# A graph layer in which half of a block's one-hot expansion moves into the block's own round

## The chip, the cores and the metric

One core of a Trainium2 chip runs the kernel. The metric is the device time of one execution in microseconds. Engines are named as the profile does: PE (TensorE, the matmuls; PEld is its weight load), DVE (VectorE), ACT (ScalarE), POOL (GpSimd), SP (SyncE, which only issues DMAs here).

## The reference

A graph of N = 12500 nodes of D = 128 features and M = 200000 edges sorted by target. Cut to what is computed:

```
h = relu(layernorm(x));  Q = h W_Q^T;  K = h W_K^T
score[e] = (Q[dst[e]] . K[src[e]]) / sqrt(128) * exp(-edge_weight[e])
per target: keep the 16 highest scores, alpha = softmax over the kept ones
agg[v] = sum over kept edges e into v of alpha[e] * (h[src[e]] W_msg^T)
out = x + relu(h W_self^T + agg)
```

## The kernel before

**Blocks and tiles.** The 12500 targets are B = 100 blocks of 125 nodes. The edges of a block lie in T = 18 tiles of 128 edges (16 for most blocks; tiles 16 and 17 only where the block has so many edges). For each tile POOL gathers the 128 source rows h[src] by an indirect DMA into `Et` (`gather`, L615); seven blocks' worth of buffers exist (`NE`), named E, Z and X in the profile (buffers 0 and 1 are E, 2 and 3 are Z, 4 to 6 are X).

**Scores.** With A = W_Q^T W_K the score of an edge is (h A)[dst] . h[src]. PE makes G = h A for the block's 125 nodes (`turn`, `project`); ACT and DVE split G into three bf16 parts (`split`, `split_rest`, `rest_of_g`). `nodes_of` on DVE makes the one-hot matrix O (nodes by edges, bf16) from the targets' numbers. `expand(b, g)` on PE multiplies each tile's O with the three parts of G, so that PSUM holds G[dst] for each edge, in five groups of tiles (4, 4, 4, 2, 4): three banks `pG`, half of `pS`, and `pT`. DVE multiplies each group with the gathered rows (`scores`, L876, steps s0 to s4), and sums each tile's rows (L881, r0 for 8 tiles and r1 for 10).

**The turned one-hot.** `turn_nodes(b, g)` on PE multiplies O with an identity matrix `identb`, which gives O transposed (edges by nodes) in the bank `pT`, in five groups of 4, 4, 4, 4, 2 tiles; ACT copies each group into OT (`turned_nodes`, L1106). All five use the one bank, one after the other.

**Selection.** `spread_scores` (L902, L905, step D) puts scores into slots, `scatter_scores` on PE (L1274) sums them with OT into a matrix nodes by slots, `choose` on DVE (L916 to L944; Sl is L922, the last step is Vl) finds the 16th highest score of a node, `gather_weights` on PE (L1254) brings thresholds back to the edges, and `weights` on DVE ends in step w (L955).

**Aggregate.** ACT scales OT by w, tile by tile (`shares_of`, L1138, 18 instructions). PE multiplies with the gathered rows (`aggregate`, L1267, 36 matmuls), ACT copies the result (`mixed`, L1125 Os, L1126 Us), PE and DVE finish (`output`, `finish`).

**Rounds.** Each engine has its instructions in one written order; semaphores named by step (`Line`) tie them. All engines run through rounds b = 0 to 101. Round b holds the products and scores of block b, the selection and aggregate of block b-1, the output of block b-2, and the expansion and turning for block b+1. On PE the order of a round is: turn(b+2), T0, Gx0 of block b+1, project(b+2), T1, Gx1, output(b-2), T2, Gx2, T3, gather_weights(b-1), T4, [wait for D(b)] Gx3, scatter_scores(b), prep_a(b+6), Gx4, aggregate(b-1). In round 99 aggregate(98) stands ahead of scatter_scores(99). DVE runs s0, s1, s2 first, then takes turns between the rest of the scores, `choose(b-1)` and `prep_meta(b+5)` (the indices and the matrix D01, L774). In rounds 0 and 1 ACT also norms the raw gathered tiles of the next blocks (`raw_apply`, L1085).

**POOL.** POOL does nothing but gathers, each behind waits in its own order. One of them ties it to the rounds (L629 to L633; LEAD_AT 79, LEAD_LESS 34, SURE 16):

```
lead = max(0, LEAD_AT - b * LEAD_LESS // 10)
a, u = divmod(b * SURE + t - lead, SURE)
if u == 6:
    AU.wait(eng, a - 3, "U")
```

So gather step t of block b, counted back by a lead that shrinks from 79 steps to none at block 24, waits for step U (the copy Us) of block a-3.

Of the kernel before, what the change touches and what calls it, by code (L numbers as in the profile page):

```python
# [27 lines left out]
def gnn_kernel(nc, x, src, dst, ew, w_self, w_msg, w_q, w_k, out):  # L28
    f32, i32, bf16, i16 = mybir.dt.float32, mybir.dt.int32, mybir.dt.bfloat16, mybir.dt.int16
# [18 lines left out]
    GG = [4, 4, 4, 2, 4]  # L48
    GQ = [4, 4, 4, 4, 2]
# [23 lines left out]
    with ctx:  # L73
        def sb(name, shape, dt=f32):
            return ctx.enter_context(nc.sbuf_tensor(name, shape, dt))

        def pb(name):
            return ctx.enter_context(nc.psum_tensor(name, [128, 512], f32))

        def sem(name):  # L80
            return ctx.enter_context(nc.semaphore(name))
# [6 lines left out]
        identb = sb("identb", [128, 128], bf16)  # L88
# [52 lines left out]
        G3 = [sb(f"G3{q}", [128, 3, 128], bf16) for q in range(2)]  # L141
# [69 lines left out]
        pG = [pb(f"pG{g}") for g in range(3)]  # L211
# [5 lines left out]
        pT = pb("pT")  # L217

        def gx(g):
            return pG[g][:, :] if g < 3 else pS[:, 256:512] if g == 3 else pT[:, :]  # L220
# [30 lines left out]
        VM = Line(sem("VM"), [f"s{g}" for g in range(5)] + ["r0", "r1", "sd", "sh", "sr", "sm", "sl", "sw", "D"])  # L251
# [5 lines left out]
        PG = Line(sem("PG"), ["Gx0", "Gx1", "Gx2", "Gx3"])  # L257
        PX = Line(sem("PX"), ["Gx4"])
        PT = Line(sem("PT"), [f"T{g}" for g in range(5)])
# [9 lines left out]
        AT = Line(sem("AT"), [f"T{g}" for g in range(5)])  # L269
# [3 lines left out]

        g0 = [sum(GG[:g]) for g in range(5)]
        q0 = [sum(GQ[:g]) for g in range(5)]
# [407 lines left out]
        def _(eng):  # L683
# [10 lines left out]
            VS.mark(eng.tensor_scalar(identb[:, :], iota[:, :], pidx[:, 0:1], None, ALU.is_equal), "identb")  # L694
# [165 lines left out]
            def scores(b):  # L860
                if b < RAW:
                    AS.wait(eng, f"raw{b}")
                for g in range(5):
                    if g == 0:
                        eng.wait_ge(s_er, b + 1)
                    for t in range(max(g0[g], 0 if b == 0 else 2), min(g0[g] + GG[g], SURE)):
                        if t != 1:
                            landed(eng, b, t)
                    if g < 4:
                        PG.wait(eng, b, f"Gx{g}")  # L870
                    else:
                        PX.wait(eng, b, "Gx4")
                    c0, n = g0[g] * 128, GG[g] * 128
                    if g == 3:
                        PS_.wait(eng, b - 1, "Sc")
                    yield VM.mark(eng.tensor_tensor(junk[:, c0:c0 + n], Et[b % NE][:, c0:c0 + n], gx(g)[:, 0:n], ALU.mult), b, f"s{g}")  # L876
                t = 0
                for k in range(2):
                    n = RED[k]
                    VM.wait(eng, b, "s1" if k == 0 else "s4")  # L880
                    yield VM.mark(eng.tensor_reduce(s[:, t:t + n], junk[:, t * 128:(t + n) * 128].rearrange("p (t d) -> p t d", d=128),  # L881
                                                    AX.X, ALU.add), b, f"r{k}")
                    t += n
# [131 lines left out]
        def _(eng):  # L1015
# [77 lines left out]
            def split(b):  # L1093
                q = b % 2
                eng.wait_ge(PB.sem, PB.at(b, "G"))
                PG.wait(eng, b - 2, "Gx3")
                PX.wait(eng, b - 2, "Gx4")
                AB.mark(eng.activation(G3[q][0:NB, 0, :], pB[0:NB, :], ACT.Copy), b, "Gh")

            def split_rest(b):  # L1100
                VB.wait(eng, b, "Gr")
                AB.mark(eng.activation(G3[b % 2][0:NB, 1, :], Gr[0:NB, :], ACT.Copy), b, "Gm")

            def turned_nodes(b, g):
                eng.wait_ge(PT.sem, PT.at(b, f"T{g}"))
                AT.mark(eng.activation(OT[b % 3][:, q0[g]:q0[g] + GQ[g], :].rearrange("p t n -> p (t n)"),  # L1106
                                       pT[:, 0:GQ[g] * 128], ACT.Copy), b, f"T{g}")

# [41 lines left out]
            for g in range(5):  # L1150
                turned_nodes(0, g)
# [44 lines left out]
        def _(eng):  # L1196
# [29 lines left out]

            def expand(b, g):
                for k in range(GG[g]):
                    t = g0[g] + k
                    for i in range(3):  # L1230
                        last = eng.matmul(gx(g)[:, k * 128:(k + 1) * 128], lhsT=O[b % 3][0:NB, t * 128:(t + 1) * 128],  # L1231
                                          rhs=G3[b % 2][0:NB, i, :], start=(i == 0), stop=(i == 2))
                return last

            def turn_nodes(b, g):
                if g == 0:
                    VM.wait(eng, b - 1, "s4")
                else:
                    AT.wait(eng, b, f"T{g - 1}")
                for k in range(GQ[g]):  # L1240
                    t = q0[g] + k
                    last = eng.matmul(pT[:, k * 128:(k + 1) * 128], lhsT=O[b % 3][0:NB, t * 128:(t + 1) * 128],  # L1242
                                      rhs=identb[0:NB, :], start=True, stop=True)
                PT.mark(last, b, f"T{g}")
# [46 lines left out]
            for g in range(4):  # L1291
                PG.mark(expand(0, g), 0, f"Gx{g}")
            for g in range(5):
                turn_nodes(0, g)
            AT.wait(eng, 0, "T4")
            PX.mark(expand(0, 4), 0, "Gx4")
# [66 lines left out]
```

## Time and profile before

| | |
|---|---|
| median of 3 runs | 2013.98 us (2013.44 to 2015.44) |
| the profiled execution | 2014.03 us |
| its span, first to last instruction | 2011.8 us |
| mean granted clock of PE | 0.867 of full speed |
| busy: PE, DVE, ACT, POOL | 1403.0, 1487.9, 1074.5, 1491.9 us |

The span is what the trace covers; the execution's time is 2.2 us more. In the trace's order of time a row has its start and its length in us; rows of one kind that follow one another are merged, with their count behind an x. Brackets give the idle time of the engine ahead of the row and what ended it.

### The profile page before, as it was taken

To read this page: it belongs to the slowest core of one execution; us is meant where nothing else is said; L and a number is where in the kernel's file an instruction comes from. 1 tells how busy PE (TensorE), PEld (TensorE's weight loads), DVE (VectorE), ACT (ScalarE), POOL (GpSimd) and SP (SyncE) were. 2 spreads that over 40 slices of the span, in tenths; PEclk is the share of its full clock that TensorE was granted. 3 is DMA by queue.
4 is the path that set the end of the run, shared out by engine and by line. 5 is a ranking of instruction groups with operands and counts; after the bars stand their busy time and mean duration, and the time that the engine had idled before them with its cause. 6 is when DMAs were issued, how large, how long until landed. Compare 5 with 4: busy or idle time off the path is not lost. (4 is left out here: it accounts for less than half of the span.)

```text
span 2011.8 us, 45575 instructions
## 1 busy us (share of the span) xinstructions
PE 1403.0 (70%) x15219; PEld 1289.3 (64%) x15220; DVE 1487.9 (74%) x5024; ACT 1074.5 (53%) x3376; POOL 1491.9 (74%) x1577
## 2 busy tenths in 40 slices
PE   1157888777767777676777767677767767677776
PEld 0157888766666666666667666666766766666665
DVE  6668999777677767767676777767777776767766
ACT  2767676554545545454554545455454545555453
POOL 7777777777777777777777777777777777777773
PEclk9968989888888898888888888888888888898888
DMA  8933333333333333333323333333333333333321
GB/s 232 281 95 88 115 106 116 102 89 99 102 86 102 88 100 94 95 102 84 103 86 102 89 99 100 88 102 88 100 96 92 97 91 101 86 102 89 97 74 33
DMA packets 120604, 205.86 MB, mean 102 GB/s; under 512 B 32268, under 2 KB 75922, under 8 KB 120172
## 3 DMA queue, kind: packets, MB, share of 16 engines
q0 software_dynamic: 50112, 102.80, 20.1%
q1 hardware_dynamic: 69627, 97.27, 14.9%
q8 instruction: 121, 1.98, 0.4%
q10 hardware_dynamic: 626, 2.84, 0.4%
q14 instruction: 118, 0.97, 0.2%
HBM read 186.34 MB, written 16.44 MB: 101 GB/s over the span
## 5 line engine op out<-in xcount | busy, mean ns | idle before, releaser
L615 POOL DMA_INDIRECT X<-H_table,idx x662 | 627.3, 948 | 202.7 <-issue 198.7
L1138 ACT ACTIVATE X<-OT,w 128x125 f32<-128x125 bf16 x1792 | 530.0, 386 | 30.8 <-DVE w L955 30.8
L615 POOL DMA_INDIRECT E<-H_table,idx x437 | 414.4, 948 | 136.4 <-issue 130.6
L1106 ACT ACTIVATE OT<-pT 128x512 bf16<-128x512 f32 (+1 forms) x500 | 274.7, 549 | 423.8 <-PE pT L1242 414.2
L615 POOL DMA_INDIRECT Z<-H_table,idx x403 | 382.0, 948 | 123.0 <-issue 119.9
L1242 PE MATMUL pT<-identb,O 125*128 125x128 bf16 x1800 | 211.2, 243 | 270.2 <-DVE X L876 251.0
L1242 PEld LDWEIGHTS pT<-identb,O 125*128 125x128 bf16 x1800 | 135.7, 108 | 319.7 <-issue 269.7
L1231 PE MATMUL pG<-G,O 125*128 125x128 bf16 x3600 | 314.6, 250 | 0.0
L1231 PEld LDWEIGHTS pG<-G,O 125*128 125x128 bf16 x3600 | 276.1, 115 | 0.1
L881 DVE TENSOR_REDUCE s<-X 128x8 f32<-128x1024 f32 x200 | 268.6, 1343 | 0.0
L1267 PE MATMUL pU<-X 128*128 128x125 f32 x1512 | 191.7, 282 | 1.6
L1274 PE MATMUL pS<-Dm,OT 128*128 128x145 bf16 x1800 | 190.5, 281 | 0.0
L1267 PEld LDWEIGHTS pU<-X 128*128 128x128 f32 x1512 | 178.7, 194 | 12.7 <-ACT X L1138 12.5
L1274 PEld LDWEIGHTS pS<-Dm,OT 128*128 128x128 bf16 x1800 | 172.7, 125 | 0.0
L1254 PE MATMUL pAW<-V,O 125*128 125x6 bf16 x1800 | 60.8, 166 | 121.3 <-DVE V L944 121.0
L1254 PEld LDWEIGHTS pAW<-V,O 125*128 125x128 bf16 x1800 | 52.3, 97 | 137.0 <-DVE V L944 136.5
L1231 PE MATMUL pS<-G,O 125*128 125x128 bf16 x600 | 63.3, 256 | 108.6 <-DVE Dm L905 108.6
L1267 PE MATMUL pU<-X,E 128*128 128x125 f32 x1080 | 137.8, 285 | 1.0
L1267 PEld LDWEIGHTS pU<-X,E 128*128 128x128 f32 x1080 | 131.1, 200 | 6.7 <-ACT X L1138 6.7
L876 DVE TENSOR_TENSOR X<-X,pG 128x512 f32<-128x512 f32 x126 | 81.7, 679 | 69.8 <-DMA X<-H_table,idx 69.8
L1125 ACT ACTIVATE Os<-pU 125x128 f32<-125x128 f32 x100 | 27.8, 278 | 184.2 <-PE pU L1267 184.2
L1267 PE MATMUL pU<-X,Z 128*128 128x125 f32 x1008 | 125.2, 281 | 0.7
(197 smaller groups left out, 2523.1 us busy)
## 6 DMA issues: line engine op xcount, KB each, us to landing
rawi<-D_table SPq DMA_DIRECT2D x50, 576.0 KB
ewt<-D_table SPq DMA_DIRECT2D x50, 576.0 KB
X<-H_table,idx POOLq DMA_INDIRECT x662
E<-H_table,idx POOLq DMA_INDIRECT x437
Z<-H_table,idx POOLq DMA_INDIRECT x403
hb<-H_table SPq DMA_DIRECT2D x100, 62.5 KB
xb<-in_x SPq DMA_DIRECT2D x100, 62.5 KB
out<-ob SPq DMA_DIRECT2D x100, 62.5 KB
```

What stands on the lines that cost most here:

```text
L615: return eng.indirect_dma_start(out=Et[q][:, t * 128:(t + 1) * 128], out_offset=None, in_=x if b < RAW else H, in_offset=bass.IndirectOffs ...
L876: yield VM.mark(eng.tensor_tensor(junk[:, c0:c0 + n], Et[b % NE][:, c0:c0 + n], gx(g)[:, 0:n], ALU.mult), b, f"s{g}")
L881: yield VM.mark(eng.tensor_reduce(s[:, t:t + n], junk[:, t * 128:(t + n) * 128].rearrange("p (t d) -> p t d", d=128), AX.X, ALU.add), b, f ...
L1106: AT.mark(eng.activation(OT[b % 3][:, q0[g]:q0[g] + GQ[g], :].rearrange("p t n -> p (t n)"), pT[:, 0:GQ[g] * 128], ACT.Copy), b, f"T{g}")
L1125: AU.mark(eng.activation(Os[0:NB, :], pO[0:NB, :], ACT.Copy), b, "self")
L1138: last = eng.activation(weighted(c)[:, t * 128:t * 128 + NB], OT[c % 3][:, t, 0:NB], ACT.Copy, scale=w[:, t:t + 1])
L1231: last = eng.matmul(gx(g)[:, k * 128:(k + 1) * 128], lhsT=O[b % 3][0:NB, t * 128:(t + 1) * 128], rhs=G3[b % 2][0:NB, i, :], start=(i == 0) ...
L1242: last = eng.matmul(pT[:, k * 128:(k + 1) * 128], lhsT=O[b % 3][0:NB, t * 128:(t + 1) * 128], rhs=identb[0:NB, :], start=True, stop=True)
L1254: last = eng.matmul(pW[:, t, :, :].rearrange("p i v -> p (i v)"), lhsT=O[b % 3][0:NB, t * 128:(t + 1) * 128], rhs=V3[0:NB, :, :].rearrange ...
L1267: last = eng.matmul(pU[:, 0:NB], lhsT=Et[d % NE][:, t * 128:(t + 1) * 128], rhs=weighted(d)[:, t * 128:t * 128 + NB], start=(k == 0 and t ...
L1274: last = eng.matmul(pS[:, 0:3 * SLOT + 1], lhsT=OT[b % 3][:, t, :], rhs=Dm[:, t, 0:3 * SLOT + 1], start=(t == 0), stop=(t == T - 1))
```

## The change

The groups become A0 (tiles 0 to 3), B0 (4 to 7), S (16, 17), A1 (8 to 11) and B1 (12 to 15). Two double banks of PSUM, `pGA` and `pGB`, hold for each of four tiles 256 columns: the turned one-hot tile beside the expanded G. G4 holds the identity ahead of the three parts of G, so one matmul of 256 columns writes both the turned tile and the first part of G, and two of 128 columns add the other parts. S keeps separate matmuls, and its turned tiles go to a part of the bank `pAW`.

A0 and B0 of block b+1 are made in round b, behind s3(b) and s4(b), which free their banks; S of block b+1 too. A1 and B1 of block b are made at the head of round b, behind s0(b) and s1(b), which free A0's and B0's banks. DVE's product of a group waits for ACT's copy of the turned tiles from the same banks. The products are taken in the order A0, B0, S, A1, B1, and r0 now stands between S and A1. On ACT the copies of A1 and B1 follow `mixed` at the head of the round. The waits of POOL are not touched.

```diff
-    GG = [4, 4, 4, 2, 4]
-    GQ = [4, 4, 4, 4, 2]
+    PART = {"A0": (0, 4), "B0": (4, 4), "S": (16, 2), "A1": (8, 4), "B1": (12, 4)}
+    ORDER = list(PART)
...
+        pGA, pGB = (ctx.enter_context(nc.psum_tensor(f"pG{k}", [128, 1024], f32)) for k in "AB")
+        pP = pAW[:, 256:512]
+        both = {g: (pGA if g[0] == "A" else pGB)[:, :].rearrange("p (k c) -> p k c", c=256) for g in ("A0", "B0", "A1", "B1")}
...
+            def product(k):
+                g = ORDER[k]
...
+                    if g == "S":
+                        PG.wait(eng, b, "S")
+                        PS_.wait(eng, b - 1, "Sc")
                     else:
-                        PX.wait(eng, b, "Gx4")
+                        AT.wait(eng, b, g)
...
+                for k in range(3):
+                    yield product(k)
+                yield summed(0)
+                for k in (3, 4):
+                    yield product(k)
+                yield summed(1)
...
             def turned_nodes(b, g):
...
+                AT.mark(eng.activation(OT[b % 3][:, t0:t0 + n, :], tx(g), ACT.Copy), b, g)
...
                 if 0 <= b - 2 < B:
                     mixed(b - 2)
+                if b < B:
+                    turned_nodes(b, "A1")
+                    turned_nodes(b, "B1")
                 if b + 2 < B:
                     turn(b + 2)
                 if b + 1 < B:
-                    turned_nodes(b + 1, 0)
+                    turned_nodes(b + 1, "A0")
...
-                    turned_nodes(b + 1, 1)
-                    turned_nodes(b + 1, 2)
+                    turned_nodes(b + 1, "B0")
+                    turned_nodes(b + 1, "S")
                 if 0 <= c < B:
                     best(c)
-                if b + 1 < B:
-                    turned_nodes(b + 1, 3)
-                    turned_nodes(b + 1, 4)
...
             def expand(b, g):
+                t0, n = PART[g]
+                for k in range(n):
+                    at = both[g][:, k, :]
+                    eng.matmul(at, lhsT=one_hot(b, t0 + k), rhs=G4[b % 2][0:NB, 0:2, :].rearrange("p i n -> p (i n)"), start=True, stop=False)
+                    for i in (2, 3):
+                        last = eng.matmul(at[:, 128:256], lhsT=one_hot(b, t0 + k), rhs=G4[b % 2][0:NB, i, :], start=False, stop=(i == 3))
+                PG.mark(last, b, g)
...
             for b in range(B + 2):
                 c, d = b - 1, b - 2
+                if b < B:
+                    VM.wait(eng, b, "s0")
+                    expand(b, "A1")
+                    VM.wait(eng, b, "s1")
+                    expand(b, "B1")
                 if b + 2 < B:
                     turn(b + 2)
                 if b + 1 < B:
                     VO.wait(eng, b + 1, "O2")
-                    turn_nodes(b + 1, 0)
                     VB.wait(eng, b + 1, "Gl")
-                    PG.mark(expand(b + 1, 0), b + 1, "Gx0")
+                    VM.wait(eng, b, "s3")
+                    expand(b + 1, "A0")
                 if b + 2 < B:
                     project(b + 2)
                 if b + 1 < B:
-                    turn_nodes(b + 1, 1)
-                    PG.mark(expand(b + 1, 1), b + 1, "Gx1")
+                    VM.wait(eng, b, "s4")
+                    expand(b + 1, "B0")
                 if d >= 0:
                     output(d)
                 if b + 1 < B:
-                    turn_nodes(b + 1, 2)
-                    PG.mark(expand(b + 1, 2), b + 1, "Gx2")
-                    turn_nodes(b + 1, 3)
+                    VA.wait(eng, min(b + LEAD, B - 1), "D01")
+                    turn_pair(b + 1)
+                    AT.wait(eng, b + 1, "S")
                 if 0 <= c < B:
                     gather_weights(c)
                 if b == B - 1:
                     aggregate(c)
-                if b + 1 < B:
-                    turn_nodes(b + 1, 4)
                 if b < B:
                     VM.wait(eng, b, "D")
                     if b + 1 < B:
-                        PG.mark(expand(b + 1, 3), b + 1, "Gx3")
+                        expand_pair(b + 1)
                     scatter_scores(b)
...
-                if b + 1 < B:
-                    AT.wait(eng, b + 1, "T4")
-                    PX.mark(expand(b + 1, 4), b + 1, "Gx4")
```

## Rows read from the trace of the kernel before

**Rows 1.** The page, busy time (share of the span) and instructions of each engine.
```profile
PE 1403.0 (70%) x15219; PEld 1289.3 (64%) x15220; DVE 1487.9 (74%) x5024; ACT 1074.5 (53%) x3376; POOL 1491.9 (74%) x1577
```

**Rows 2.** Order of time on POOL: start us, us, engine, line, operation [idle before].
```profile
1022.98 0.94 POOL L615 DMA_INDIRECT Z<-H_table,idx  x1 [0.30 <-issue]
1024.23 0.94 POOL L615 DMA_INDIRECT Z<-H_table,idx  x1 [0.30 <-issue]
...
1981.20 0.94 POOL L615 DMA_INDIRECT E<-H_table,idx  x1 [0.30 <-issue]
```

**Rows 3.** Waits of all engines: us in total, times, longest us.
```profile
POOL X L615 <- issue: 198.7, 649, 1.1
```

**Rows 4.** Two stretches: us, each engine's busy us (instructions), granted clock, DMA.
```profile
160.00:350.00 190.00, 169.29 (x1996) 155.06 (x1997) 181.74 (x620) 131.25 (x421) 142.28 (x151) 0.92 0.37 109
...
1000.00:1195.00 195.00, 140.49 (x1510) 129.96 (x1509) 141.64 (x470) 99.22 (x318) 147.35 (x157) 0.84 0.33 95
```

**Rows 5.** Order of time on ScalarE and POOL, the early rounds, matrix step Us.
```profile
174.41 0.27 ACT L1126 ACTIVATE Us<-pU 128x125 f32<-128x125 f32 x1
...
175.45 0.94 POOL L615 DMA_INDIRECT E<-H_table,idx  x1 [2.31 <-ACT Us L1126]
...
318.09 0.27 ACT L1126 ACTIVATE Us<-pU 128x125 f32<-128x125 f32 x1
```

**Rows 6.** Order of time on POOL, first gather of block 23.
```profile
474.89 0.94 POOL L615 DMA_INDIRECT Z<-H_table,idx  x1 [0.30 <-issue]
```

**Rows 7.** Order of time on PE, ScalarE and DVE, one early round.
```profile
301.04 0.67 DVE L876 TENSOR_TENSOR X<-X,pT 128x512 f32<-128x512 f32 x1
...
303.00 0.24 DVE L920 TENSOR_REDUCE S<-pS 125x48 f32<-125x96 f32 x1
...
303.24 0.27 PE L1221 MATMUL pBC<-ident,hb 125*128 125x125 f32 x1
...
303.35 0.38 PE L1242 MATMUL pT<-identb,O 125*128 125x128 bf16 x4
...
303.57 0.83 PE L1231 MATMUL pG<-G,O 125*128 125x128 bf16 x12
...
303.92 0.62 ACT L1106 ACTIVATE OT<-pT 128x512 bf16<-128x512 f32 x1
...
305.52 0.19 DVE L922 TENSOR_TENSOR over<-pS,S 125x48 f32<-125x48 f32 x1
...
310.60 1.33 PE L1274 MATMUL pS<-Dm,OT 128*128 128x145 bf16 x18
...
311.34 5.32 ACT L1138 ACTIVATE X<-OT,w 128x125 f32<-128x125 bf16 x18 [0.30 <-DVE w L955]
...
317.71 0.27 PE L1221 MATMUL pBC<-ident,hb 125*128 125x125 f32 x1
```

**Rows 8.** Order of time, rounds 1 and 2, raw tiles on ScalarE and step Sl.
```profile
131.82 5.86 ACT L1085 ACTIVATE Z<-Z,rnmr,rrstd 128x128 f32<-128x128 f32 x15
...
137.87 0.20 DVE L922 TENSOR_TENSOR over<-pS,S 125x48 f32<-125x48 f32 x1
...
152.67 6.65 ACT L1085 ACTIVATE Z<-Z,rnmr,rrstd 128x128 f32<-128x128 f32 x17 [0.54 <-DVE rnmr L832]
...
159.50 0.20 DVE L922 TENSOR_TENSOR over<-pS,S 125x48 f32<-125x48 f32 x1
```

**Rows 9.** Order of time on DVE and ScalarE at the end of the run.
```profile
1979.00 0.69 DVE L876 TENSOR_TENSOR X<-E,pG 128x512 f32<-128x512 f32 x1 [4.05 <-DMA E<-H_table,idx]
...
1979.56 0.27 ACT L1126 ACTIVATE Us<-pU 128x125 f32<-128x125 f32 x1
```

**Rows 10.** Order of time on PE, a later round.
```profile
1014.81 2.40 PE L1274 MATMUL pS<-Dm,OT 128*128 128x145 bf16 x18
...
1017.22 1.45 PE L1231 MATMUL pT<-G,O 125*128 125x128 bf16 x12
```

More of the change, by code:

```diff
@@ L87, in gnn_kernel @@
         boffp = sb("boffp", [128, B])
-        identb = sb("identb", [128, 128], bf16)
         thr = sb("thr", [128, 1])
@@ L140, in gnn_kernel @@
         hT = [sb(f"hT{q}", [128, 128]) for q in range(5)]
-        G3 = [sb(f"G3{q}", [128, 3, 128], bf16) for q in range(2)]
+        G4 = [sb(f"G4{q}", [128, 4, 128], bf16) for q in range(2)]
         Gr = sb("Gr", [128, 128])
@@ L210, in gnn_kernel @@
         pB, pC = pBC[:, 0:128], pBC[:, 128:256]
-        pG = [pb(f"pG{g}") for g in range(3)]
+        pGA, pGB = (ctx.enter_context(nc.psum_tensor(f"pG{k}", [128, 1024], f32)) for k in "AB")
+        pG = [pGA[:, 0:512], pGA[:, 512:1024], pGB[:, 0:512]]
         pS = pb("pS")
@@ L216, in gnn_kernel, with tx @@
         pM = pU[:, 256:384]
-        pT = pb("pT")
+        pT = pGB[:, 512:1024]
+        pP = pAW[:, 256:512]
+        both = {g: (pGA if g[0] == "A" else pGB)[:, :].rearrange("p (k c) -> p k c", c=256) for g in ("A0", "B0", "A1", "B1")}
         def gx(g):
-            return pG[g][:, :] if g < 3 else pS[:, 256:512] if g == 3 else pT[:, :]
+            return both[g][:, :, 128:256] if g != "S" else pS[:, 256:512].rearrange("p (k c) -> p k c", c=128)
+        def tx(g):
+            return both[g][:, :, 0:128] if g != "S" else pP.rearrange("p (k c) -> p k c", c=128)
         s_x = [sem(f"s_x{c}") for c in range(NCH)]
@@ L250, in gnn_kernel @@
         SEL = ["deg", "pen", "Shm", "Sl", "Sm", "m8a", "top", "mr1", "m8b", "thr", "cnt", "Vh", "Vr", "Vm", "Vl"]
-        VM = Line(sem("VM"), [f"s{g}" for g in range(5)] + ["r0", "r1", "sd", "sh", "sr", "sm", "sl", "sw", "D"])
+        VM = Line(sem("VM"), ["s0", "s1", "s2", "r0", "s3", "s4", "r1", "sd", "sh", "sr", "sm", "sl", "sw", "D"])
         VW = Line(sem("VW"), SEL + ["we", "dx", "ge", "w", "rec"])
@@ L256, in gnn_kernel @@
         VO = Line(sem("VO"), ["O0", "O1", "O2"])
-        PG = Line(sem("PG"), ["Gx0", "Gx1", "Gx2", "Gx3"])
-        PX = Line(sem("PX"), ["Gx4"])
-        PT = Line(sem("PT"), [f"T{g}" for g in range(5)])
+        PG = Line(sem("PG"), ORDER)
+        PT = Line(sem("PT"), ["S"])
         PM = Line(sem("PM"), ["self", "agg0", "agg1", "agg2", "agg3", "out"])
@@ L268, in gnn_kernel @@
         AE = Line(sem("AE"), ["ed"])
-        AT = Line(sem("AT"), [f"T{g}" for g in range(5)])
+        AT = Line(sem("AT"), ORDER)
         AU = Line(sem("AU"), ["self", "U"])
@@ L272, in gnn_kernel @@
         AB = Line(sem("AB"), ["hT", "Gh", "Gm"])
-        g0 = [sum(GG[:g]) for g in range(5)]
-        q0 = [sum(GQ[:g]) for g in range(5)]
         p0 = [sum(GP[:g]) for g in range(4)]
@@ L693, in _ @@
             VS.mark(eng.tensor_scalar(ident[:, :], iota[:, :], pidx[:, 0:1], None, ALU.is_equal), "ident")
-            VS.mark(eng.tensor_scalar(identb[:, :], iota[:, :], pidx[:, 0:1], None, ALU.is_equal), "identb")
+            for q in range(2):
+                last = eng.tensor_scalar(G4[q][:, 0, :], iota[:, :], pidx[:, 0:1], None, ALU.is_equal)
+            VS.mark(last, "identb")
             for q in range(NM):
@@ L862, in scores @@
                     AS.wait(eng, f"raw{b}")
-                for g in range(5):
-                    if g == 0:
+                def product(k):
+                    g = ORDER[k]
+                    t0, n = PART[g]
+                    if k == 0:
                         eng.wait_ge(s_er, b + 1)
-                    for t in range(max(g0[g], 0 if b == 0 else 2), min(g0[g] + GG[g], SURE)):
+                    for t in range(max(t0, 0 if b == 0 else 2), min(t0 + n, SURE)):
                         if t != 1:
@@ L878, in scores @@
-                for k in range(2):
-                    n = RED[k]
-                    VM.wait(eng, b, "s1" if k == 0 else "s4")
-                    yield VM.mark(eng.tensor_reduce(s[:, t:t + n], junk[:, t * 128:(t + n) * 128].rearrange("p (t d) -> p t d", d=128),
-                                                    AX.X, ALU.add), b, f"r{k}")
-                    t += n
+                    if g == "S":
+                        PG.wait(eng, b, "S")
+                        PS_.wait(eng, b - 1, "Sc")
+                    else:
+                        AT.wait(eng, b, g)
@@ new lines, in product, with summed @@
+                    rows = slice(t0 * 128, (t0 + n) * 128)
+                    VM.mark(eng.tensor_tensor(junk[:, rows].rearrange("p (t d) -> p t d", d=128),
+                                              Et[b % NE][:, rows].rearrange("p (t d) -> p t d", d=128), gx(g), ALU.mult), b, f"s{k}")
+                def summed(k):
+                    t, n = (0, RED[0]) if k == 0 else (RED[0], RED[1])
+                    VM.wait(eng, b, "s1" if k == 0 else "s4")
+                    VM.mark(eng.tensor_reduce(s[:, t:t + n], junk[:, t * 128:(t + n) * 128].rearrange("p (t d) -> p t d", d=128),
+                                              AX.X, ALU.add), b, f"r{k}")
@@ L1095, in split @@
                 eng.wait_ge(PB.sem, PB.at(b, "G"))
-                PG.wait(eng, b - 2, "Gx3")
-                PX.wait(eng, b - 2, "Gx4")
-                AB.mark(eng.activation(G3[q][0:NB, 0, :], pB[0:NB, :], ACT.Copy), b, "Gh")
+                PG.wait(eng, b - 2, "B1")
+                AB.mark(eng.activation(G4[q][0:NB, 1, :], pB[0:NB, :], ACT.Copy), b, "Gh")
             def split_rest(b):
                 VB.wait(eng, b, "Gr")
-                AB.mark(eng.activation(G3[b % 2][0:NB, 1, :], Gr[0:NB, :], ACT.Copy), b, "Gm")
+                AB.mark(eng.activation(G4[b % 2][0:NB, 2, :], Gr[0:NB, :], ACT.Copy), b, "Gm")
             def turned_nodes(b, g):
-                eng.wait_ge(PT.sem, PT.at(b, f"T{g}"))
-                AT.mark(eng.activation(OT[b % 3][:, q0[g]:q0[g] + GQ[g], :].rearrange("p t n -> p (t n)"),
-                                       pT[:, 0:GQ[g] * 128], ACT.Copy), b, f"T{g}")
+                t0, n = PART[g]
+                if g == "S":
+                    eng.wait_ge(PT.sem, PT.at(b, "S"))
+                else:
+                    eng.wait_ge(PG.sem, PG.at(b, g))
+                AT.mark(eng.activation(OT[b % 3][:, t0:t0 + n, :], tx(g), ACT.Copy), b, g)
             def share(b):
@@ L1149, in _ @@
             split_rest(1)
-            for g in range(5):
+            for g in ("A0", "B0", "S"):
                 turned_nodes(0, g)
@@ L1225, in project, with one_hot, expand_pair, turn_pair @@
                 PB.mark(eng.matmul(pB[0:NB, :], lhsT=hT[b % 5][:, 0:NB], rhs=A[:, :], start=True, stop=True), b, "G")
+            def one_hot(b, t):
+                return O[b % 3][0:NB, t * 128:(t + 1) * 128]
             def expand(b, g):
[L1228 to L1244, printed above, removed]
+                t0, n = PART[g]
+                for k in range(n):
[4 more added lines that the diff above has]
+                PG.mark(last, b, g)
+            def expand_pair(b):
+                t0, n = PART["S"]
+                for k in range(n):
+                    for i in (1, 2, 3):
+                        last = eng.matmul(gx("S")[:, k, :], lhsT=one_hot(b, t0 + k), rhs=G4[b % 2][0:NB, i, :], start=(i == 1), stop=(i == 3))
+                PG.mark(last, b, "S")
+            def turn_pair(b):
+                AT.wait(eng, b - 1, "S")
+                t0, n = PART["S"]
+                for k in range(n):
+                    last = eng.matmul(tx("S")[:, k, :], lhsT=one_hot(b, t0 + k), rhs=G4[0][0:NB, 0, :], start=True, stop=True)
+                PT.mark(last, b, "S")
             def output(d):
@@ L1290, in _ @@
             VB.wait(eng, 0, "Gl")
[L1291 to L1296, printed above, removed]
+            expand(0, "A0")
+            expand(0, "B0")
+            expand_pair(0)
+            VA.wait(eng, LEAD - 1, "D01")
+            turn_pair(0)
+            AT.wait(eng, 0, "S")
             prep_a(5)
```

11 lines of the change are left out of this document (2 added, 9 removed).

## The prediction

> **What bounds the kernel now.** I read the page's busy times first. No engine is full: PE 70%, DVE 74%, POOL 74% [rows 1]. POOL's own order of time says more. In the middle of the run a gather begins every 1.25 us: 0.94 busy, then 0.30 that the profile calls issue [rows 2]. The waits give the same for the whole run: 649 of these pauses before gathers into X are 198.7 us, so 0.31 each [rows 3]; what POOL waited for anything else is a few us. All but 13 of POOL's 1577 instructions [rows 1] are gathers; 1564 at 1.25 us are 1955 us, and POOL is the bound from its first gather to the last one at 1981.20 [rows 2]. A block takes 15.64 x 1.25 = 19.5 us.
>
> But not everywhere. From 160 to 350 us DVE is busy 181.74 of 190 us, against 141.64 of 195 later [rows 4]. Gathering starts early and runs blocks ahead; the rounds of compute then go as fast as DVE lets them and catch up. U(1) of ScalarE ends its matrix step at 174.41 and U(11) at 318.09, so a round is 14.37 us there [rows 5]. POOL is tied to these rounds: before gather step 6 of "block" a (counted with a lead that shrinks 3.4 steps a block) it waits for U(a-3). While the lead shrinks, a block of 16 steps moves a by 19.4/16, so one a lasts 16/19.4 x 19.5 = 16.1 us of POOL's time. With rounds of 14.37 us the wait costs 2.31 us once, at U(1) [rows 5], and then margin grows by 1.7 us a round. **So the question for the change is how long a round gets when nothing waits for gathers, against two numbers: 16.1 us in the first 23 blocks, 19.5 us after.**
>
> **The change, part by part.** *TensorE's work.* Gone are the 18 turning matmuls as instructions of their own; back come 16 matmuls of 256 columns in place of 16 of 128, and 2 that turn the pair. A group of 12 matmuls of 128 columns takes 0.83 us, 69 ns each; 18 of 145 columns take 1.33, 74 ns each [rows 7]. No row has 256 columns. Below, it costs no more than 128: 69 ns; above, twice: 138 ns. I take 125, nearer to the upper end, since the 17 columns from 128 to 145 already add 5 ns. A group of four tiles is then 4 x 125 + 8 x 69 = 1.05 us (0.83 to 1.10). TensorE saves about 1 us a round, off the path: it is not what a round waits for. The Trainium skill, "TensorE: Matmul & The Clock Gate", section "Back-to-back issue gap", lists 262 cycles for 256 columns, which at 2.4 GHz is 109 ns; by that page a group would be 0.99 us and the round 0.1 us shorter. No run here shows that width yet.
>
> *ScalarE's copies and VectorE's products.* Same element counts, so 0.62 us for four tiles [rows 7] and 0.67 us a product; a PSUM read with a stride, which no row shows, I cost at nothing (bound: as much again, 0.6 us on the one copy and the one product that the round will wait for; gain none, as the elements are the same). The identity in G4 and the pair's own matmuls stand in TensorE's pause before Vl: nothing.
>
> *The order.* This is the part that counts. A1(b) and B1(b), half of the block's expansion, are now issued at the head of round b on TensorE, so behind aggregate(b-2), the last thing of round b-1. That aggregate waits for ScalarE's 18 scaled tiles, which wait for w(b-2). And DVE's products s3(b), s4(b) wait for the copies of A1 and B1. Before, all five groups of block b were expanded in round b-1, and DVE's products waited for no TensorE work of their own round. Now one loop passes through all engines each round: w -> shares -> aggregate -> A1, B1 -> copy -> s3, s4 -> r1 -> selection -> w. Its length, from the round at 303 us, with t = 0 where the aggregate ends (303.24, TensorE's next instruction) [rows 7]:
> - A1 ends 1.05, B1 2.10. ScalarE begins 0.19 after a group's end (303.35 + 0.38 to 303.92). Copy of A1 1.24 to 1.86, s3 from 1.95 to 2.6; copy of B1 2.29 to 2.9, s4 from 3.0.
> - From s4 to the next DVE instruction 0.59 (301.04, 0.67 long, overlapped), then the segment sum L920, D01 and r1 as before: 303.00 to 305.52 = 2.52. The step "Sl" (L922) so starts at 3.0 + 0.59 + 2.52 = 6.1; it was 305.52 - 303.24 = 2.3.
> - From there nothing changes: 305.52 to the end of the next aggregate at 317.71 = 12.2.
>
> Sum: 18.3 us. r0 now goes ahead of s3, and the pair's product too, but they only fill DVE's wait. Behind the waiting s3 stand the whole selection, D01 and the next w; TensorE's scatter and ScalarE's shares wait for those. The 12 matmuls that stood between scatter and aggregate are gone, which helps nothing, as the aggregate ends 1.05 us after the last share (311.34 + 5.32 = 316.66, against 317.71). I add 0.2 for rounds in which scatter runs at the lower clock (below): **18.5 us** a round, bounds 17.8 (256 columns as cheap as 128) and 20.0 (A1 and B1 at the lower clock, worked out below).
>
> *What 18.5 costs.* Over 16.1, so POOL stalls at every U until the lead is used up, at about gather 7 of block 23, which waits for U(20). That gather is now at 474.89 + 6 or 7 x 1.25 = 483.0 [rows 6]. In the new kernel: in rounds 1 and 2 the copies A1, B1 stand behind ScalarE's norming of the raw tiles. Round 1: norming ends 137.7, copies to 138.9, s4 139.0, Sl 142.1 against 137.87 [rows 8]; of the 4.2 I carry 3, my estimate of what waits later in that round leave of it. Round 2: norming ends 159.3 + 3 = 162.3, Os and Us 0.45, two copies, s4 164.1, Sl 167.2 against 159.50 [rows 8]; from Sl to U is 318.09 - 305.52 = 12.6, so U(1) at 179.8, or 182.1 if the lag of the old round stays; I take 180.5 (it was 174.41). Then U(20) = 180.5 + 19 x 18.5 = 532.0, and with its 0.3 the gather starts at 532.3. Late by 49.3 us. From block 24 on POOL needs 19.5 us a block and compute 18.5, so nothing is added and nothing given back, as POOL stays the bound to its last gather.
>
> *The tail.* At b = 99 the first three products no longer need tile 11, so DVE's wait of 4.05 us at 1979.00 goes [rows 9]; but gather_weights(98) now stands on TensorE behind A1(99), B1(99) (2.1 us, not before the aggregate of block 97 ends) and the output. The earlier r0 brings w(97) forward by some 1.4. I take -1.5 (bounds -4.1, the whole wait, and +2.1, both groups uncovered). Behind it the chain is as before.
>
> The profiled execution took 2014.0 us, 2.2 beyond its span, and the median is 2013.98, so the sum stands for both: 2014.0 + 49.3 - 1.5 = 2061.8, **2062 us**.
>
> **The rivals.** *Compute bound all through (0.18).* If a round passes 19.5 us the gathers never lead again. The granted clock of the early stretch is 0.92, of a later one 0.84 [rows 4]; after a pause TensorE runs scatter in 2.40 instead of 1.33 us and twelve matmuls in 1.45 instead of 0.83 [rows 7, 10], that is at 1.2 GHz. With A1 and B1 at that level (4 x 242 + 8 x 121 = 1.94 us each) the loop is 20.0. Then U(97) = 180.5 + 96 x 20.0 = 2100.5, and the end of the execution 34.5 behind it as now (2014.0 less 1979.56 [rows 9]): 2135; at 19.7 it is 2106. For it: new pauses on TensorE (5.5 to 8.9 in the loop). Against: A1 follows five us of aggregate without a pause, and the 0.83 at 303.57 stands at the same place. The Trainium skill, same page, section "HAM oscillation — how this bites in real kernels", says that an engine that pauses between bursts falls back to the half clock and starts the next one cold; the slow scatter after its wait agrees, 2.40 against 1.33. By that rule alone this rival's time holds.
>
> *No change (0.08).* DVE's wait for A1 is not there, because the aggregate is done much before DVE comes to s3: a round stays under 16.1, time 2010 to 2018. The round at 303 speaks against it: s4 began 2.2 us before the aggregate ended.
>
> *Faster (0.08).* The one mechanism: the saving after the last tile. r0, pen and dec are done before tile 15 lands, and if compute's round is then shorter than 14.37, U(1)'s stall of 2.31 goes, the tail gives 4.05: 2014.0 - 6.4 = 2007.6. It decides where the new loop is under 14.37, 4 us less than I find; only the tail's part of it looks likely.
>
> *The forecast (0.66)* spans rounds of 17.8 to 19.2 us: 2014.0 - 1.5 + 19 x (17.8 - 18.5) + 49.3 = 2048, less 6 if no start-up delay comes (2042), to 2075; its own range is 2040 to 2080. The whole range, with a part of the clock rival, is 2030 to 2106; outside are most of the two small cases and the slow end of the clock's. A measurement tells about 0.2% (4 us) from no change: faster 0.08, same 0.08, slower 0.84.
>
> **What would show it.** In the trace after: POOL waits for "Us" at nearly every a from 1 to 20, some 49 us in sum; none after 550 us. Us starts 18.5 us apart between 180 and 530. DVE's product before L918 waits about 3.4 us for ScalarE's copy in each of these rounds. The 256-column matmuls group in 1.05 us. The last gather starts near 2030. I am wrong on the mechanism if those Us are under 16.1 us apart, and on the size if they are over 19.5.

## The result and the profile after

The changed kernel takes 2055.95 us (2055.48 to 2056.28) against 2014.71 us beside it: 1.0207 times, 95% interval 1.0194 to 1.0219. It is slower by 41 us. The profiled execution has a span of 2053.4 us, 41.6 more than before, and a mean granted clock of 0.829 (before: 0.867).

The page's busy times, to be held against [rows 1]:

```profile
PE 1351.8 (66%) x13619; PEld 1268.8 (62%) x13620; DVE 1484.5 (72%) x5025; ACT 1073.5 (52%) x3376; POOL 1491.3 (73%) x1577
```

Every engine does as much or less: PE 51 us less, DVE and ACT the same. Nothing in this row says 41 us slower. The waits (engine, line, what ended the wait: us in total, times, longest) do:

```profile
DVE X L881 <- ACT OT L1121: 383.3, 102, 5.9
...
POOL Z L617 <- ACT Us L1140: 16.6, 6, 4.5
...
POOL E L617 <- ACT Us L1140: 14.1, 5, 4.1
...
POOL X L617 <- ACT Us L1140: 11.5, 3, 5.7
```

DVE waits 383.3 us for ACT's copies of the turned tiles, a wait that the kernel before did not have. Most of it costs nothing: late in the run it stands where DVE waited for gathers before (its waits for gathers fall from 373.0 us to 74.7). What costs is below it. POOL, which had waited for Us 2.31 us once, has 14 waits that the profile puts down to Us, 42.2 us in all. Two of these are its ordinary pause of 0.30. Two long ones, before the gathers at 434.82 and 453.82, are put down to "issue", but begin 1.1 and 1.2 us behind U(15) at 433.76 and U(16) at 452.64, as the others do behind their U. So there are 14 stalls for the twenty U, all before 530 us, with 49.2 us of idle time in them. In order of time, U(1) and U(20), the same gather before (L615) and after (L617) the change, those two stalls, and the last gather, against [rows 5, 6, 2]:

```profile
176.71 0.27 ACT L1140 ACTIVATE Us<-pU 128x125 f32<-128x125 f32 x1
...
434.82 0.94 POOL L617 DMA_INDIRECT X<-H_table,idx  x1 [2.01 <-issue]
...
453.82 0.94 POOL L617 DMA_INDIRECT X<-H_table,idx  x1 [5.57 <-issue]
...
482.39 0.94 POOL L615 DMA_INDIRECT Z<-H_table,idx  x1 [0.30 <-issue]
...
525.27 0.27 ACT L1140 ACTIVATE Us<-pU 128x125 f32<-128x125 f32 x1
...
526.31 0.94 POOL L617 DMA_INDIRECT Z<-H_table,idx  x1 [4.54 <-ACT Us L1140]
...
2024.52 0.95 POOL L617 DMA_INDIRECT E<-H_table,idx  x1 [0.31 <-issue]
```

U(1) to U(20) are 348.6 us, 18.35 a round where it had been 14.37. The gather that waits for U(20), the seventh of block 23, stands at 526.31 where it stood at 482.39, late by 43.9. The last gather is late by 2024.52 - 1981.20 = 43.3, so all of the loss is made before block 24 and nothing is added behind it. From the last gather to the end of the span are 28.9 us, before 30.6. That is the sum: +43.3 - 1.7 = +41.6.

In the early stretch DVE is busy 146.50 of 190 us, where it had been 181.74 [rows 4], and TensorE is granted 0.84 where it had 0.92:

```profile
160.00:350.00 190.00, 135.58 (x1400) 128.10 (x1401) 146.50 (x498) 104.09 (x331) 124.07 (x131) 0.84 0.31 89
```

One early round, for [rows 7]: the rest of the aggregate, the first matmul of A1, ACT's copies, DVE's s3 and s4, Sl, and A1 of the next round:

```profile
299.90 5.42 PE L1288 MATMUL pU<-X,E 128*128 128x125 f32 x36
...
305.16 0.27 PE L1248 MATMUL pGA<-G,O 125*128 125x256 bf16 x1
...
305.27 0.27 PE L1250 MATMUL pGA<-G,O 125*128 125x128 bf16 x2
...
305.38 0.27 PE L1248 MATMUL pGA<-G,O 125*128 125x256 bf16 x1
...
306.24 0.60 ACT L1121 ACTIVATE OT<-pGA 128x512 bf16<-128x512 f32 x1 [0.44 <-PE pGA L1250]
...
306.97 0.69 DVE L881 TENSOR_TENSOR X<-Z,pGA 128x512 f32<-128x512 f32 x1 [4.73 <-ACT OT L1121]
...
307.12 0.60 ACT L1121 ACTIVATE OT<-pGB 128x512 bf16<-128x512 f32 x1 [0.29 <-PE pGB L1250]
...
307.85 0.69 DVE L881 TENSOR_TENSOR X<-Z,pGB 128x512 f32<-128x512 f32 x1
...
310.98 0.20 DVE L934 TENSOR_TENSOR over<-pS,S 125x48 f32<-125x48 f32 x1
...
323.30 0.27 PE L1248 MATMUL pGA<-G,O 125*128 125x256 bf16 x1
```

A1 starts at 305.16 and its next tile at 305.38; the copy of A1 begins 1.08 behind the aggregate's end, s3 1.81, the copy of B1 1.96, s4 2.69, Sl 5.82. s3 had to wait: DVE stood idle 4.73 us (3.9 in the mean of the twenty rounds from 178 to 527 us; the forecast had 3.4). The next aggregate ends at 323.30, 18.14 after this one.

The same steps can be added up in each of the twenty rounds that begin with U(1) to U(20). From the end of the aggregate's last matmul to Sl are 5.7 us, from Sl to w 5.5, from w to the first share 0.2, the shares 5.3, and from the last share to the end of the next aggregate 1.2 to 2.5, in the mean 1.6: 18.3 in all. Only the last term varies by more than 0.3 us.

### The profile page after: what moved, and what is told of

Same layout as the page of the kernel before. It is cut to its first block and busy times, and to the rows that moved or that the text cites. A ratio compares the mean times of both kernels' runs of the same rounds, so it can differ in the third digit from the quotient of the medians.

```text
span 2053.4 us, 42477 instructions
## 1 busy us (share of the span) xinstructions
PE 1351.8 (66%) x13619; PEld 1268.8 (62%) x13620; DVE 1484.5 (72%) x5025; ACT 1073.5 (52%) x3376; POOL 1491.3 (73%) x1577
## 5 line engine op out<-in xcount | busy, mean ns | idle before, releaser
L617 POOL DMA_INDIRECT X<-H_table,idx x662 | 627.4, 948 | 221.1 <-issue 206.3
L617 POOL DMA_INDIRECT E<-H_table,idx x437 | 414.1, 948 | 146.6 <-issue 130.4
L617 POOL DMA_INDIRECT Z<-H_table,idx x403 | 381.6, 947 | 137.7 <-issue 120.2
L1275 PEld LDWEIGHTS pAW<-V,O 125*128 125x128 bf16 x1800 | 55.1, 101 | 354.9 <-issue 348.6
L1248 PE MATMUL pGA<-G,O 125*128 125x256 bf16 x800 | 191.2, 276 | 79.4 <-DVE X L881 79.4
L1295 PE MATMUL pS<-Dm,OT 128*128 128x145 bf16 x1800 | 237.6, 326 | 1.4 <-DVE Dm L917 1.4
L1248 PE MATMUL pGB<-G,O 125*128 125x256 bf16 x800 | 195.7, 281 | 51.5 <-DVE X L881 51.2
L1121 ACT ACTIVATE OT<-pGA 128x512 bf16<-128x512 f32 x200 | 119.4, 597 | 146.5 <-PE pGA L1250 144.4
L1250 PE MATMUL pGB<-G,O 125*128 125x128 bf16 x1600 | 195.5, 224 | 0.0
L1250 PE MATMUL pGA<-G,O 125*128 125x128 bf16 x1600 | 191.4, 221 | 0.0
L881 DVE TENSOR_TENSOR X<-X,pGA 128x512 f32<-128x512 f32 x84 | 57.1, 679 | 162.6 <-ACT OT L1121 150.4
L1250 PEld LDWEIGHTS pGB<-G,O 125*128 125x128 bf16 x1600 | 160.9, 101 | 12.1
L1250 PEld LDWEIGHTS pGA<-G,O 125*128 125x128 bf16 x1600 | 158.1, 99 | 11.8
L1121 ACT ACTIVATE OT<-pGB 128x512 bf16<-128x512 f32 x200 | 119.4, 597 | 61.8 <-PE pGB L1250 53.0
```

What stands on the lines that cost most here:

```text
L617: return eng.indirect_dma_start(out=Et[q][:, t * 128:(t + 1) * 128], out_offset=None, in_=x if b < RAW else H, in_offset=bass.IndirectOffs ...
L881: VM.mark(eng.tensor_tensor(junk[:, rows].rearrange("p (t d) -> p t d", d=128), Et[b % NE][:, rows].rearrange("p (t d) -> p t d", d=128), ...
L1121: AT.mark(eng.activation(OT[b % 3][:, t0:t0 + n, :], tx(g), ACT.Copy), b, g)
L1248: eng.matmul(at, lhsT=one_hot(b, t0 + k), rhs=G4[b % 2][0:NB, 0:2, :].rearrange("p i n -> p (i n)"), start=True, stop=False)
L1250: last = eng.matmul(at[:, 128:256], lhsT=one_hot(b, t0 + k), rhs=G4[b % 2][0:NB, i, :], start=False, stop=(i == 3))
L1275: last = eng.matmul(pW[:, t, :, :].rearrange("p i v -> p (i v)"), lhsT=O[b % 3][0:NB, t * 128:(t + 1) * 128], rhs=V3[0:NB, :, :].rearrange ...
```

## Experiments

All run beside the kernel before on the same chip. "Before" was 2014.60 us in the first group (E1 to E4), 2015.57 in the second (E5 to E7), 2014.16 in the third (E8, E9).

**E1 and E2: loosen POOL's tie to the rounds, in the changed kernel and in the one before.**

```diff
-    LEAD_AT = 79
-    LEAD_LESS = 34
+    LEAD_AT = 96
+    LEAD_LESS = 8
```

> The changed kernel with only POOL's tie to the rounds loosened: LEAD_AT 79 to 96, LEAD_LESS 34 to 8, so that the lead lasts all the run. Theory (the 41 us are stalls of POOL at the waits for U while a round takes 18.35 us against the 16.1 us that the shrinking lead allows; a round itself is shorter than the 19.5 us of a block's gathers): rounds stay about 18.35 us, POOL then waits only for the buffer of block 1 at block 8 (some 3 us), the time is 2014 us (2011 to 2017). Rival (compute rounds or shared DMA and PSUM traffic slow the kernel everywhere, the tie only shows it): 2040 us or more.

> The kernel before with the same looser tie (96 and 8). Theory: its rounds of 14.4 us never met the tie but once (2.31 us at U(1)), so only that goes and the buffer of block 1 costs about 0.8: 2013 us (2011.5 to 2014.5), not 2 us from before. Rival (a longer lead in itself gains or loses time, by more transfers at once): off by more than 4 us either way.

Measured: E1 2015.05 us (ratio 1.0006, 0.9996 to 1.0016); E2 2011.33 us (0.9984, 0.9975 to 0.9994). Two numbers in a wait of POOL give back the 41 us of the change. The rounds are as long as they were: U(1) at 177.73 and U(20) at 525.73 in E1's trace, 18.32 a round. The last gather comes at 1983.28, against 2024.52:

```profile
1983.28 0.94 POOL L617 DMA_INDIRECT E<-H_table,idx  x1 [0.30 <-issue]
```

So a round of 18.3 us does no harm where POOL may run ahead of it; and the same loosening gives the kernel before 3.3 us, not 41. E2 lies 0.2 us below its expected range. Any slowdown of the gathers by traffic is ruled out as the cause. The change still brings no gain of its own: with the long lead in both, the changed kernel is 3.7 us behind the one before, 2015.05 against 2011.33.

**E3: shrink the lead more slowly in the changed kernel** (LEAD_LESS 20 for 34).

> The changed kernel with LEAD_LESS 20 in place of 34: the lead is used up at block 39 and one a lasts 17.4 us of POOL's time. Theory: the binding wait is U(36) before gather 7 of block 39, at 176.7 + 35 x 18.35 = 819.0, where that gather naturally starts at 793.6; late by 25.7, time 2014.7 + 25.7 - 1.7 = 2039 us (2034 to 2044). Rival (the loss is a fixed cost of the new rounds, whatever the lead): 2056.

Measured: 2036.7 us (1.0103, 1.0086 to 1.0120). The binding wait is the one named, U(36) at 818.39 for 819.0:

```profile
818.39 0.27 ACT L1140 ACTIVATE Us<-pU 128x125 f32<-128x125 f32 x1
...
819.43 0.94 POOL L617 DMA_INDIRECT X<-H_table,idx  x1 [0.72 <-ACT Us L1140]
```

The time is 2.3 us under the 2039 expected and inside the range. The loss is 22.1 us, so a fixed cost of the new rounds, independent of the lead, is out.

**E4: the kernel before, with the dependence alone.**

```diff
                     if g == 3:
                         PS_.wait(eng, b - 1, "Sc")
+                        PM.wait(eng, b - 2, "agg3")
```

> The kernel before with one wait more: DVE's product s3(b) waits until aggregate(b-2) has ended. Nothing is expanded later, nothing is wider. Theory (the dependence of the products on the aggregate's end makes the loop through all engines): Sl starts 5.06 us behind the aggregate's end, a round is 17.25 us, U(20) at 174.4 + 19 x 17.25 = 502.2 against 483.0: 2034 us (2026 to 2042). Rival (the loss comes from the wide matmuls, the strided PSUM reads or the copies in one bank with them): 2015.

Measured: 2058.85 us (1.0218, 1.0201 to 1.0235), outside the expected range on the slow side. The mechanism is confirmed: this one wait, with nothing wider and nothing expanded later, costs the kernel before 44 us, a little more than the whole change. Its size was missed by 25 us: a round is (526.33 - 174.34) / 19 = 18.53 us, not 17.25. The trace of an early round (scatter, the twelve matmuls of Gx4, the aggregate's end, s3 with its wait, Sl; and U(20)):

```profile
296.12 2.40 PE L1275 MATMUL pS<-Dm,OT 128*128 128x145 bf16 x18
...
298.52 1.22 PE L1232 MATMUL pT<-G,O 125*128 125x128 bf16 x12
...
303.87 0.27 PE L1222 MATMUL pBC<-ident,hb 125*128 125x125 f32 x1
...
304.17 0.42 DVE L877 TENSOR_TENSOR X<-Z,pS 128x256 f32<-128x256 f32 x1 [3.71 <-PE pU L1268]
...
309.15 0.20 DVE L923 TENSOR_TENSOR over<-pS,S 125x48 f32<-125x48 f32 x1
...
526.33 0.27 ACT L1127 ACTIVATE Us<-pU 128x125 f32<-128x125 f32 x1
```

Sl stands 5.28 behind the aggregate's end, near the 5.06 expected. What was left out is the other half of the loop. With the new pause TensorE runs scatter at the lower clock, 2.40 us and not 1.33, and behind it Gx4 in 1.22 and not 0.83, so the aggregate ends 7.3 us after w begins (296.55 in the same trace); before it was 6.6 (311.13 to 317.71). This is one of the milder rounds. Over twenty rounds the aggregate ends 1.6 to 3.2 us behind the last share, 2.4 in the mean, where the sum had taken 1.05 from the round at 303 us: that term makes up the 1.3 us a round that was missed.

**E5: the changed kernel with the wide matmul undone.**

```diff
-                    eng.matmul(at, rhs=G4[b % 2][0:NB, 0:2, :])
-                    for i in (2, 3):
+                    eng.matmul(at[:, 0:128], rhs=G4[b % 2][0:NB, 0, :])
+                    for i in (1, 2, 3):
```

(The weights' operand, the reshaping of the two blocks and the start and stop marks are left out.)

> The changed kernel with its 256-column matmul undone into two of 128 columns, order and banks unchanged: four matmuls a tile instead of three. Theory (A1 and B1 stand on the loop, so TensorE's time for them counts once each in every early round): a tile took 0.22 us, four narrow ones take 4 x 0.069 = 0.28, a group 1.10 instead of 0.88, s4 begins 0.44 us later, 19 rounds: +8 us, 2064 us (2059 to 2068). Rival (TensorE's work is covered, only the order of waits counts): 2056, within 2 us.

Measured: 2057.27 us (1.0206, 1.0190 to 1.0221), so 1.3 us from the changed kernel, within the two intervals: the rival, but not for its reason. A tile's matmuls in order of time, and U(20):

```profile
305.58 0.22 PE L1248 MATMUL pGA<-G,O 125*128 125x128 bf16 x1
...
305.64 0.33 PE L1250 MATMUL pGA<-G,O 125*128 125x128 bf16 x3
...
305.80 0.22 PE L1248 MATMUL pGA<-G,O 125*128 125x128 bf16 x1
...
526.81 0.27 ACT L1140 ACTIVATE Us<-pU 128x125 f32<-128x125 f32 x1
```

The next tile begins 0.22 us after this one, as in the changed kernel: a matmul of 128 columns takes 0.056 us of TensorE, one of 256 takes 0.11. My 69 ns was 0.83 / 12 of a merged row, and such a row holds the 0.22 to 0.27 us that the last matmul needs to pass through; (0.83 - 0.22) / 11 is 55 ns. To the 0.01 us of these rows the fused matmul is as long as the two it replaces, so whether TensorE's time for A1 counts was not tested by this run.

**E6 and E7: A1 and B1 inside the aggregate, from round 3 on, with the lead as it was and with the long lead.** (At their old places they stay for rounds 0 to 2 alone; those lines are left out.)

```diff
             def aggregate(d, ahead=None):
...
                     PM.mark(last, d, f"agg{k}")
+                    if ahead is not None and k < 2:
+                        VM.wait(eng, ahead, f"s{k}")
+                        expand(ahead, ("A1", "B1")[k])
...
+                if b >= 3 and b < B:
+                    turned_nodes(b, "A1")
+                    turned_nodes(b, "B1")
                 if 0 <= b - 2 < B:
                     mixed(b - 2)
```

> The changed kernel with A1(b), B1(b) moved up on TensorE, into aggregate(b-2) behind its first and second part, and their copies ahead of Os and Us on ScalarE, from round 3 on; the lead as it was. Theory (what is lost is the serial place of A1, B1 and their copies behind the aggregate): B1 ends about when the shares do, s4 begins 1.4 us after the last share instead of 3.7, a round is 15.6 us at the high clock and 17.2 where scatter runs at the lower, 16.3 in the mean; POOL waits 4 us at U(1) and little after: 2016 us (2011 to 2024). Rival (the wait of the products on any TensorE work of their own round costs, wherever that stands, for instance through TensorE's waits for s0 and s1 inside the aggregate): 2040 or more.

> The kernel of the experiment before with the long lead (96 and 8). Theory: rounds never reach the tie, POOL waits 3 us for block 1's buffer at block 8, the tail is 2 us or more shorter than before's since r0 and the selection come earlier: 2012 us (2009 to 2015), so as fast as the kernel before with the long lead. Rival (rounds near 19.5 us at the lower clock make the tail late): 2016 or more.

Measured: E6 2034.26 us (1.0100, 1.0085 to 1.0116), E7 2017.05 us (1.0008, 0.9999 to 1.0017). Both are outside what I expected, E6 between theory and rival. Half of the loss goes with the place of A1 and B1; a round is (501.27 - 178.11) / 19 = 17.01 us, not 16.3. The rows of one round (shares, aggregate's rest, copy of B1, s4, and the next scatter), U(20), and the early stretch:

```profile
286.94 5.33 ACT L1152 ACTIVATE X<-OT,w 128x125 f32<-128x125 bf16 x18 [0.30 <-DVE w L967]
...
294.26 2.00 PE L1291 MATMUL pU<-X,E 128*128 128x125 f32 x16
...
294.46 0.60 ACT L1121 ACTIVATE OT<-pGB 128x512 bf16<-128x512 f32 x1 [1.46 <-PE pGB L1253]
...
295.19 0.69 DVE L881 TENSOR_TENSOR X<-Z,pGB 128x512 f32<-128x512 f32 x1 [1.13 <-ACT OT L1121]
...
303.49 2.40 PE L1301 MATMUL pS<-Dm,OT 128*128 128x145 bf16 x18
...
501.27 0.27 ACT L1140 ACTIVATE Us<-pU 128x125 f32<-128x125 f32 x1
...
160.00:350.00 190.00, 151.45 (x1526) 145.38 (x1526) 158.46 (x529) 112.45 (x359) 132.66 (x140) 0.81 0.32 97
```

The rule of the waits holds to about 1 us: behind U(20) at 501.27 the gather starts at 502.31, 19.9 late, and the time is 18.7 above before. What I mis-sized is the round. The expectation gave 15.6 us with scatter at the high clock and 17.2 at the lower, and took a mean of 16.3; in this trace all 21 scatters from 170 to 530 us are slow ones (2.40 us in the round shown; the clock granted in the stretch is 0.81), and the round is near the 17.2. B1's copy begins 0.2 us behind its last matmul, but that matmul is late, as scatter, prep_a and the first part of the aggregate stand ahead of it: s4 begins at 295.19, 2.9 us behind the last share, and not 1.4. E7's time is the rival's, its mechanism is not: a round takes 17.1 us there, far from 19.5. Against the kernel before beside it E7 is 1.5 us slower and E1 0.5, with intervals that overlap: moving the groups into the aggregate shows no gain once the lead is long.

**E8 and E9: the one part that shortens the tail, in the kernel before** (r0 behind s1, ahead of s2; E8 with the long lead too).

```diff
+                def summed(k):
...
                 for g in range(5):
+                    if g == 2:
+                        yield summed(0)
...
-                for k in range(2):
...
+                yield summed(1)
```

> The kernel before with the one part of the change that shortens the tail, done alone: the first sum r0 right behind s1, ahead of s2 and of the wait for tile 11 (all expansion stays a round ahead), and the long lead (96 and 8). Theory (after the last tile's landing only s4 and r1 are left, and in round 99 the selection of block 98 no longer waits for tile 11): the scatter of block 99 begins at about 1990.3 instead of 1992.5, so 2.2 us; with the 3.3 us that the long lead gave, 5.5 us below the kernel before (4 to 7). Rival (the aggregate of block 98 sets the scatter's begin and TensorE's lower clock keeps it there): the long lead's 3.3 us alone.

> The same early sum r0 in the kernel before, with the lead as it was. Theory: the tail's 2.2 us alone (1 to 3), a ratio of 0.9989. Rival: nothing, within 1 us.

Measured: E8 2009.84 us (0.9981, 0.9972 to 0.9990), E9 2011.59 us (0.9989, 0.9980 to 0.9998). E9's rows at the end of the run: s1 with its wait, the last gather, s4, and the last scatter (L1277); in its place in order of time the last scatter of the kernel before (L1274).

```profile
1975.04 0.69 DVE L885 TENSOR_TENSOR X<-E,pG 128x512 f32<-128x512 f32 x1 [0.58 <-DMA E<-H_table,idx]
...
1982.40 0.94 POOL L615 DMA_INDIRECT E<-H_table,idx  x1 [0.30 <-issue]
...
1985.62 0.69 DVE L885 TENSOR_TENSOR X<-E,pT 128x512 f32<-128x512 f32 x1 [1.84 <-issue]
...
1991.26 1.33 PE L1277 MATMUL pS<-Dm,OT 128*128 128x145 bf16 x18 [1.60 <-DVE Dm L908]
...
1992.48 1.33 PE L1274 MATMUL pS<-Dm,OT 128*128 128x145 bf16 x18
```

The wait of 4.05 us for tile 11 [rows 9] no longer stands before the selection. By the clock of the trace the last scatter begins only 1.2 us earlier, 1991.26 against 1992.48; but in this execution the last gather is 1.2 us late, 1982.40 against 1981.20. From the last gather to the last scatter are 8.86 us, before 11.28: the 2.4 us of the tail fit the 2.2 forecast and the 2.6 gained. E8 is 4.3 us below before, inside the expected range, and the fastest version here, 46 us below the changed kernel.

## Why the prediction was right

**The bound and the condition.** Forecast: POOL is the bound, and a change matters only by how long a round gets against 16.1 us while the lead shrinks and 19.5 after. Shown by E1, E3 and E6: three other pairs of round and lead gave the time to within 2.5 us from the wait they make binding, once the length of the round is read from the trace. E4 shows the other half, that the tie of the products to the aggregate's end is enough to make the round this long.

**The loop.** Forecast 18.3 + 0.2 = 18.5 us, measured 18.35. Term by term behind the aggregate's end: copy of A1 1.24 (measured 1.08), s3 1.95 (1.81), copy of B1 2.29 (1.96), s4 3.0 (2.69), Sl 6.1 (5.82). All are early, mostly by TensorE's group, costed at 1.05 us and measured at 0.88, since 125 + 2 x 69 ns a tile should have been 110 + 2 x 55. The rows at hand gave the right number had I taken the fill of the last matmul out of the merged row. The time from the last share to the aggregate's end brought the mean back to 18.35: 1.2 to 2.5 us behind a scatter at the lower clock, where I had 1.05 and allowed 0.2 more. That scatter is slow in all 19 rounds from 170 to 530 us, not in some. The read of PSUM with a stride, costed at nothing, did cost next to nothing: ACT's copies of four tiles take 597 ns in the mean, before 591, and DVE's products of four tiles 680, before 678. TensorE's saving, put at about 1 us a round and off the path, was 0.5. The Trainium skill ("TensorE: Matmul & The Clock Gate", section "Back-to-back issue gap") gives 262 cycles of 2.4 GHz, 109 ns, for an isolated matmul of 256 columns and 134, 56 ns, for one of 128; the 110 and 55 ns of these traces agree. The 81 ns that it gives for 128 columns in a stream of matmuls with weight loads is not borne out in these bursts of 12.

**The start.** U(1) forecast at 180.5, measured 176.71: 3.8 us too late, the largest miss. I moved rounds 1 and 2 back by the copies behind the norming, but not round 0 forward. Three turned groups and no longer five stand ahead of the norming at 110.72 before, 105.96 after, and round 1's norming begins and ends 3 us earlier than before, 134.65 against 137.68 [rows 8]. So nothing was left of the 3 us that I carried into round 2. Its norming begins at 152.58 (before: 152.67), Sl stands at 164.28 where I had 167.2, and Sl to U(1) is 12.4 for the 12.6 forecast. The sum without the carry gives 176.8; the rest of the miss is the 0.7 that I added for a lag. The rows of round 0's norming in both kernels (L1097 after, L1085 before), of rounds 1 and 2 after, and Sl:

```profile
105.96 6.64 ACT L1097 ACTIVATE E<-E,rnmr,rrstd 128x128 f32<-128x128 f32 x17
...
110.72 6.63 ACT L1085 ACTIVATE E<-E,rnmr,rrstd 128x128 f32<-128x128 f32 x17
...
128.01 6.64 ACT L1097 ACTIVATE Z<-Z,rnmr,rrstd 128x128 f32<-128x128 f32 x17 [0.54 <-DVE rrstd L834]
...
152.58 6.64 ACT L1097 ACTIVATE Z<-Z,rnmr,rrstd 128x128 f32<-128x128 f32 x17 [0.54 <-DVE rnmr L836]
...
164.28 0.19 DVE L934 TENSOR_TENSOR over<-pS,S 125x48 f32<-125x48 f32 x1
```

**The sum.** U(20) forecast 532.0, measured 525.27; of the 6.7 us, 3.8 are the start and 2.9 are 19 rounds of 0.15. Two small slips go the other way: the gather begins 1.04 behind Us's start (as it did before, 174.41 to 175.45 [rows 5]), not 0.3, and its old place was 482.39, not 483.0. The delay is 43.9 at that gather and 43.3 at the last one, for 49.3; the tail -1.7 for -1.5, the time 2056 for 2062. The stalls hold 49.2 us of idle time, as forecast. That agreement is luck: the forecast took them for the delay, but 0.3 us of each is the ordinary pause, and 2.0 us stood there before the change.

**The rivals.** Compute bound all through: no; after block 24 nothing is added, though the clock did fall as that rival said, from 0.92 to 0.84 in the early stretch. What did not come is its condition, A1 and B1 at the lower clock: each of the 80 groups of 12 matmuls into pGA and pGB from 170 to 530 us takes 0.82 or 0.83 us from its first start to its last. It is scatter that ran at 2.40 us, and that reaches the loop only through the time from the last share to the aggregate's end: with 1.2 us there in every round, the least seen here and what the kernel before has where its scatter is fast, a round would be 17.9, so about 0.4 of the 18.35 us go with it. The other two would have needed rounds under 16.1 and 14.37 us. The small gain on which the faster rival stood is real, and in E9 stands alone.

## What to carry to other kernels

An engine that is not full can still set the time through a wait that ties the bound engine to it: find that wait, work out the rate that it demands stage by stage, and hold the new length of a round against that rate, not against the engine's busy share. Here, work moved from the round before into a block's own round cost its whole chain (matmul, copy, product and the signals between), though each engine did less or the same. Where two stages run at different rates, a constant that was tuned for the old round has to be set again with the new one: E1 gave back 41 us with two numbers.

## What the runs showed of the hardware

A matmul of 256 columns in bf16 takes 0.11 us and one of 128 takes 0.055 at the high clock, each with a weight load of its own; fusing two that share their weights saved no time here. Reading four tiles from PSUM with a stride of 256 columns was as fast as reading them side by side, within 1%.

Scatter shows the clock of the early rounds most plainly. From 170 to 530 us it took the long 2.40 us (in place of 1.33) in all 19 rounds of the changed kernel and all 21 of E6, while in the kernel before 11 of 22 took over 1.9. What TensorE did before differs too: from 160 to 350 us it has 5 pauses of over 1.2 us in the kernel before, 21 in the changed one and 23 in E6. In the changed kernel's round shown above they stand ahead of gather_weights (3.29 us) and of the six matmuls before scatter (1.27 us).

The clock granted in the early stretch went 0.92, 0.84, 0.81 as the kernel went from the one before to the changed one and to E6; in E6 TensorE was busy for more of that stretch than in the changed kernel, 151.45 us against 135.58, so its busy share alone does not order them, and what does was not tried.
